# Quantised weights by GpSimd beside the first MLP, and the FFN's input rows by GpSimd with block statistics in PSUM

## The edit

While the MLP runs, VectorE makes only the weights' block statistics; GpSimd makes the ratio and the rounding, with plain two-operand operations, and ScalarE the magnitude and the clamp in three pieces a matrix. The MLP's hidden rows are rectified in place in PSUM and their high part is cast by ScalarE; VectorE only subtracts. The layer norm's row factors come in two parts. Weight tiles are transposed gate, up, down; the low parts of gate and up are VectorE's, and the first two pairs of input rows are quantised between them. In the FFN, pairs 2 to 7 of the input rows get their statistics on VectorE and all the rest on GpSimd; the statistics of the hidden rows lie in PSUM (bank 6), and the down product shares bank 7 with the transposed inputs. The order within a step changes on VectorE, ScalarE and TensorE, and the half-height sixth hidden tile is padded to full height.

```diff
...
         mlp = ExitStack()
-        hid = sb("hid", [P, 2, FH, 2 * P], F32, mlp)
+        beyond_hid = sb("beyond_hid", [P, 2, FH, 2 * P], F32, mlp)
         hT_hi = sb("hT_hi", [P, 2, FH, 2 * P], F32R, mlp)
         hT_lo = sb("hT_lo", [P, 2, FH, 2 * P], F32R, mlp)
-        upd = sb("upd", [P, 2, D], F32, mlp)
+        beyond_hT = sb("beyond_hT", [P, 2, D], F32, mlp)
         mlp.close()
         mlp_w.close()
...
         fm = sb("fm", [P, 2 * D], F32, ffn)
-        fs = sb("fs", [P, 2, 2 * D // BLK], F32, ffn)
...
         fhm = sb("fhm", [P, INTER], F32, ffn)
-        fhs = sb("fhs", [P, 2, INTER // BLK], F32, ffn)
         fhT_hi = sb("fhT_hi", [P, 2, len(FI), P], F32R, ffn)
         fhT_lo = sb("fhT_lo", [P, 2, len(FI), P], F32R, ffn)
         ffn.close()
         att.close()
+        down_of, xt_of = ps[:, 7, 0:D], ps[:, 7, D:2 * D]
+        fhs = ps[:, 6, 0:2 * (INTER // BLK)].rearrange("p (a n) -> p a n", a=2)
...
@@ -369,14 +372,19 @@
             return eng.tensor_tensor(d, bcast(src, 1, HPB), bcast(k_mask[:, 0:HPB], 2, M), ALU.mult)
-        W_LOW = 4 + len(FI)
-        W_ORDER = [(0, g) for g in range(4)] + [(2, g) for g in range(len(FI))] + [(1, g) for g in range(4)]
+        W_LOW = 8
...
             def mlp_split(c, par):
                 for h in range(2):
-                    wait(dve, ml["relu"], 2 * c + h + 1)
+                    wait(dve, ml["high"], 2 * c + h + 1)
                     if h == 0:
                         wait(dve, ml["down"], 2 * (c - 1))
-                    hi, lo, src = (flat(a[:, par, 2 * h:2 * h + 2]) for a in (hT_hi, hT_lo, hid))
-                    split(hi, lo, src).then_inc(ml["split"], 1)
+                    hi, lo = (flat(a[:, par, 2 * h:2 * h + 2]) for a in (hT_hi, hT_lo))
+                    dve.tensor_tensor(lo, ps[:, 2 * par + h], two_parts(hi), ALU.subtract).then_inc(ml["split"], 1)
...
+            def f_stat(v, s):
+                ch.link(dve.tensor_reduce(s[:, 0], v.rearrange("p (g k) -> p g k", k=BLK), AX.X, ALU.max, apply_absolute_value=True))
+                ch.link(dve.tensor_scalar(s[:, 0], s[:, 0], 1.0 / 6.0, 1e-12, ALU.mult, ALU.max))
+                return dve.reciprocal(s[:, 1], s[:, 0])
+            def w_stat(n):
+                dve.wait_ge(ld[("gu", "up", "d")[n]], 16 if n == 2 else 32)
+                w, a, sc = w_parts(n)
+                f_stat(w, sc).then_inc(fw["stat"], 1)
             mlp_split(0, 0)
-            per = 12
-            with dve.Fori(0, 3) as i:
-                ch.loop(i, per)
-                for k in range(2):
-                    mlp_split(2 * i + k + 1, 1 - k)
-                    mlp_residual(2 * i + k)
-            ch.end(3, per)
-            mlp_split(7, 1)
-            mlp_residual(6)
-            mlp_residual(7)
+            dve.wait_ge(ml["weights"], 3)
+            w_stat(0)
+            for c in range(TILES // 2):
+                if c + 1 < TILES // 2:
+                    mlp_split(c + 1, (c + 1) % 2)
+                mlp_residual(c)
+                if c < 2:
+                    w_stat(c + 1)
+                if c == SOON // 2:
+                    aggregate(1, last=SOON)
             barrier(dve, 3)
-            aggregate(1)
+            aggregate(1, first=SOON)
...
+            def f_round(v, a, m, s, between=None):
                 ch.link(dve.scalar_tensor_tensor(out=a, in0=m, scalar=MAGIC, in1=a, op0=ALU.max, op1=ALU.add))
                 ch.link(dve.scalar_tensor_tensor(out=a, in0=m, scalar=MAGIC, in1=a, op0=ALU.max, op1=ALU.subtract))
+                if between is not None:
+                    f_residual(between)
                 return dve.scalar_tensor_tensor(out=v.rearrange("p (g k) -> p g k", k=BLK), in0=a.rearrange("p (g k) -> p g k", k=BLK),
                                                 scalar=-1.0, in1=bcast(s[:, 0], 2, BLK), op0=ALU.mult, op1=ALU.mult)
...
-            def w_ratio(n):
-                dve.wait_ge(ld[("gu", "up", "d")[n]], 16 if n == 2 else 32)
-                f_ratio(*w_parts(n)).then_inc(fw["ratio"], 1)
-            def w_round(n, k):
-                w, a, sc = w_parts(n)
-                dve.wait_ge(fw["mag"], k + 1)
-                f_round(w, a, w, sc).then_inc(fw["quant"], 1)
-            dve.wait_ge(fw["zero"], 1)
-            w_ratio(0)
-            w_ratio(2)
-            w_round(0, 0)
-            w_ratio(1)
-            w_round(2, 1)
-            w_round(1, 2)
-            for at in range(W_LOW, len(W_ORDER)):
+            def w_low(at):
                 dve.wait_ge(fw["hi"], at + 1)
                 (hi, lo), src = w_tile(*W_ORDER[at], at)
-                dve.tensor_tensor(lo, src, two_parts(hi), ALU.subtract)
-            barrier(dve, 4)
+                dve.tensor_tensor(lo, src, two_parts(hi), ALU.subtract).then_inc(fw["lo"], 1)
...
+            def f_xstat(p):
+                wait(dve, fs_["xnorm"], p + 1)
+                wait(dve, fs_["xq"], p - 1)
+                s = fs[:, p % 2]
+                ch.link(dve.tensor_reduce(s[:, 0], fx[:, :].rearrange("p (g k) -> p g k", k=BLK), AX.X, ALU.max, apply_absolute_value=True))
+                ch.link(dve.tensor_scalar(s[:, 0], s[:, 0], 1.0 / 6.0, 1e-12, ALU.mult, ALU.max))
+                dve.reciprocal(s[:, 1], s[:, 0]).then_inc(fs_["xstat"], 1)
             def f_xround(p):
                 wait(dve, fs_["xmag"], p + 1)
                 wait(dve, fs_["xt"], 2 * (p - 1))
-                f_round(fn[:, p % 2], fa[:, :], fm[:, :], fs[:, :, :]).then_inc(fs_["xq"], 1)
+                f_round(fn[:, p % 2], fa[:, :], fm[:, :], fs[:, p % 2]).then_inc(fs_["xq"], 1)
+            for p in range(2):
+                f_xscale(p)
+                w_low(4 * p)
+                w_low(4 * p + 1)
+                f_xround(p)
+                w_low(4 * p + 2)
+                w_low(4 * p + 3)
+            barrier(dve, 4)
...
             def f_hround(t, par):
                 wait(dve, fs_["hmag"], t + 1)
-                f_round(fh[:, par], fha[:, :], fhm[:, :], fhs[:, :, :]).then_inc(fs_["hq"], 1)
+                f_round(fh[:, par, 0:INTER], fha[:, :], fhm[:, :], fhs[:, :, :], t - 1 if t else None).then_inc(fs_["hq"], 1)
             def f_residual(t):
                 wait(dve, fs_["down"], t + 1)
-                dve.scalar_tensor_tensor(out=x_sb[:, t], in0=ps[:, 6, 0:D], scalar=tanh_g[:, 2:3],
+                dve.scalar_tensor_tensor(out=x_sb[:, t], in0=down_of, scalar=tanh_g[:, 2:3],
                                          in1=x_sb[:, t], op0=ALU.mult, op1=ALU.add).then_inc(fs_["res"], 1)
             def f_step(t):
                 f_prod(t, t % 2)
                 f_scale(t, t % 2)
+                if t >= 2:
+                    wait(dve, fs_["res"], t - 1)
+                    moments(t - 2)
                 if t % 2 == 0 and t + 4 < TILES:
-                    f_xscale(t // 2 + 2)
-                if t % 2 and t + 3 < TILES:
-                    f_xround(t // 2 + 2)
+                    f_xstat(t // 2 + 2)
                 f_hround(t, t % 2)
-                if t:
-                    f_residual(t - 1)
-                    wait(dve, fs_["res"], t)
-                    moments(t - 1)
-            for p in range(2):
-                f_xscale(p)
-                f_xround(p)
             for t in range(TILES):
                 f_step(t)
-                if t == EARLY:
-                    aggregate(2, last=EARLY)
-            f_residual(15)
-            wait(dve, fs_["res"], 16)
-            moments(15)
+            aggregate(2, last=EARLY)
+            wait(dve, fs_["res"], TILES - 1)
+            moments(TILES - 2)
+            f_residual(TILES - 1)
+            wait(dve, fs_["res"], TILES)
+            moments(TILES - 1)
             aggregate(2, first=EARLY)
             barrier(dve, 5)
...
+            pool.wait_ge(ml["weights"], 3)
+            def w_ratio(n):
+                w, a, sc = w_parts(n)
+                blocks = lambda v: v.rearrange("p (g k) -> p g k", k=BLK)
+                pool.wait_ge(fw["stat"], n + 1)
+                ch.link(pool.tensor_scalar(sc[:, 1], sc[:, 1], TIES_DOWN, None, ALU.mult))
+                pool.tensor_tensor(blocks(a), blocks(w), bcast(sc[:, 1], 2, BLK), ALU.mult).then_inc(fw["ratio"], 1)
+            def w_round(n):
+                w, a, sc = w_parts(n)
+                blocks = lambda v: v.rearrange("p (g k) -> p g k", k=BLK)
+                pool.wait_ge(fw["mag"], 3 * (n + 1))
+                ch.link(pool.tensor_tensor(a, a, w, ALU.add))
+                ch.link(pool.tensor_tensor(a, a, w, ALU.subtract))
+                pool.tensor_tensor(blocks(w), blocks(a), bcast(sc[:, 0], 2, BLK), ALU.mult).then_inc(fw["quant"], 1)
+            def mlp_rows(part, first, last):
+                inverse_deviation(1, part, first=first, last=last)
+                pool.wait_ge(rs[1], 2 * part - 1)
+                r = slice(first, last)
+                ch.link(pool.tensor_tensor(shift1[:, r], mv[:, 1, r, 0], rstd[:, 1, r], ALU.mult))
```

(197 more changed lines are left out.)

81 lines of the change are left out of this document (34 added, 47 removed).

## The program it belongs to

```python
x = x + tanh(g_xattn[0]) * (relu(out @ W1 + b1) @ W2 + b2)      # out: attention of layer 0

def fp4_quant_dequant(x):            # blocks of 16 along the last dim
    scale = maximum(max(abs(xb), axis=-1, keepdims=True) / 6.0, 1e-12)
    idx = searchsorted(_MID, abs(xb / scale))
    return _GRID[idx] * sign(xb) * scale

def fp4_linear(x, w):
    return einsum('bsk,nk->bsn', fp4_quant_dequant(x), fp4_quant_dequant(w))

gate = fp4_linear(layernorm(x), w_gate)          # w_gate, w_up: 704 x 256
h = silu(gate) * fp4_linear(layernorm(x), w_up)
x = x + tanh(g_ffn[0]) * fp4_linear(h, w_down)   # w_down: 256 x 704
...                                              # layer 1: attention, mixture of experts
```

## The kernel as it stood

| what | before |
|---|---|
| time, median of 3 runs | 720.57 us (720.38 to 720.75) |
| the profiled execution's own time, its span | 721.67 us, 719.9 us |
| VectorE: last moments of the MLP begin | 190.10 us |
| VectorE: weight statistics begin | 191.81 us |
| VectorE: last rounding of weights begins | 221.60 us |
| VectorE: first product of the FFN (line 771) begins | 243.27 us |
| granted TensorE clock, 195 to 220 us | 0.50 |
| granted TensorE clock, 170 to 190 us and 245 to 250 us | 1.00 |
| GpSimd busy, 200 to 250 us | 0.00 us |
| busy over the span: PE, DVE, ACT, POOL | 582.6, 524.5, 344.8, 270.3 us |

### Its profile

How to read it: one execution, slowest core, us unless ns; L and a number is a source line. 1 busy time by engine, 2 the same in 40 slices (tenths; PEclk the granted TensorE clock), 3 DMA queues, 4 the chain that set the end, 5 groups by cost and what they waited for, 6 DMA issues and landing times.

```text
span 719.9 us, 15611 instructions
## 1 busy us (share of the span) xinstructions
PE 582.6 (81%) x5546; PEld 497.4 (69%) x5546; DVE 524.5 (73%) x1115; ACT 344.8 (48%) x869; POOL 270.3 (38%) x282
## 2 busy tenths in 40 slices
PE   6668999899426899999975899997805999999950
PEld 4257787699423788888864788886703899999940
DVE  6458899578996699999882688986578455445537
ACT  2736677432125545554433567764320655555520
POOL 3547787700200000000010468888323455555420
PEclk9999999999856899999997799999855999999995
DMA  8020000030000000000001400000580222222229
GB/s 234 6 66 2 2 3 2 3 120 1 0 0 0 1 1 1 1 1 1 0 1 30 147 2 3 2 2 3 176 292 24 66 74 79 77 74 82 67 74 314
DMA packets 27731, 36.69 MB, mean 51 GB/s; under 512 B 4156, under 2 KB 22397, under 8 KB 27530
## 3 DMA queue, kind: packets, MB, share of 16 engines
q1 hardware_dynamic: 23914, 25.48, 11.0%
q0 software_dynamic: 3744, 10.23, 4.5%
HBM read 26.39 MB, written 9.31 MB: 50 GB/s over the span
## 4 chain that ended last, share of the span: by engine, by line
PE 30%; DVE 26%; issue 5%; DMA 2%; ACT 2%; POOL 1%; SPq 1%; POOLq 0%; DVEq 0%; ACTq 0%
PE ps L1423 8%; PE ps L1424 7%; PE ps L1425 7%; PE ps L1828 2%; DVE fhs L713 2%; DVE fh L771 2%; DVE smax L598 2%; DVE x_sb L950 2%; PE ps L1539 2%; DVE prob L603 2%; DVE fha L722 2%; DMA el_w<-in_L_ffn_W_dram 1%; DVE fh L723 1%; DVE fha L721 1%; PE ps L1508 1%
## 5 line engine op out<-in xcount | busy, mean ns | idle before, releaser
L980 POOL TENSOR_TENSOR rstd<-mv,eps_col 128x4 f32<-128x4 f32 (+3 forms) x9 | 1.8, 203 | 265.4 <-DVE mv L489 265.4
L1017 POOL TENSOR_TENSOR p_lo<-prob,p_hi 128x616 f16<-128x616 f32 x64 | 87.1, 1361 | 4.0
L478 DVE CAST ehT_hi<-ehid 128x512 fp32r<-128x512 f32 x39 | 16.6, 427 | 62.4 <-ACT ehid L1400 62.4
L1172 ACT ACTIVATE prob<-prob 128x616 f32<-128x616 f32 x64 | 46.0, 718 | 29.4 <-DVE prob L603 29.2
L1011 POOL CAST p_hi<-prob 128x616 f16<-128x616 f32 x64 | 44.6, 696 | 40.7 <-ACT prob L1172 40.5
L1081 POOL DMA_INDIRECT y_rows<-rn,dst_row x39 | 38.7, 992 | 56.3 <-DVE rn L931 56.3
L603 DVE TENSOR_TENSOR prob<-ps,smax 128x308 f32<-128x308 f32 x128 | 55.3, 473 | 2.2
L1180 ACT ACTIVATE pT<-ps 128x512 f32<-128x512 f32 (+1 forms) x96 | 46.5, 520 | 19.0 <-PE ps L1524 18.5
L1077 POOL DMA_INDIRECT rn<-x_rows,src_row x39 | 39.6, 1016 | 34.9 <-DVE dst_row L896 23.3
L1539 PEld LDWEIGHTS ps<-vbd_flat,pT 128*128 128x128 f16 x1600 | 43.3, 96 | 12.8 <-ACT pT L1180 7.3
L1539 PE MATMUL ps<-vbd_flat,pT 128*128 128x34 bf16 (+1 forms) x1600 | 46.1, 182 | 5.5 <-DVE x_sb L627 1.6
(11 more groups left out here) (300 smaller groups left out, 1945.3 us busy)
## 6 DMA issues: line engine op xcount, KB each, us to landing
el_w<-in_L_ffn_W_dram SPq DMA_DIRECT2D x16, 512.0 KB, 7.3
eh_w<-y_rows SPq DMA_DIRECT2D x16, 256.0 KB, 5.9
x_sb<-in_x_dram SPq DMA_DIRECT2D x4, 512.0 KB, 8.0
x_rows<-rn SPq DMA_DIRECT2D x4, 512.0 KB, 9.2
out_dram<-x_sb SPq DMA_DIRECT2D x16, 128.0 KB, 3.5
stage<-in_L_xattn_W_dram SPq DMA_DIRECT2D x2, 512.0 KB, 4.0
eb<-in_L_ffn_b_dram SPq DMA_DIRECT2D x1, 1024.0 KB, 9.5
w<-in_L_ffn_w_down_dram SPq DMA_DIRECT2D x1, 704.0 KB, 7.6
```

Of the source, the lines that this page charges most:

```text
L1017: pool.tensor_tensor(p_lo[:, t % 2, c], prob[:, t % 2, c], p_hi[:, t % 2, c], ALU.subtract).then_inc(s["lo"], 1)
L1172: act.activation(prob[:, par, c], prob[:, par, c], ACT.Exp).then_inc(s["exp"], 1)
```

## On the chip

Run time went down by 4.4%.

The changed kernel takes 688.95 us (median of 4 runs, 685.67 to 692.08) against 720.53 us (720.38 to 720.75): a ratio of 0.9561, 95% interval 0.9515 to 0.9607, or 31.6 us less. The profiled execution of the changed kernel has a span of 687.9 us.

The account below looks back on a forecast made before the run. The prediction took VectorE to bound both stretches, weight quantisation after the MLP and the FFN. From 720.6 us it took 19 us for the earlier first product and 7 us over the FFN: 694.6, rounded to 695 us, range 684 to 708.

Parts of the forecast that it names:

- the two terms: Weight quantisation between MLP and FFN, forecast to save 19 us, and the FFN stage, forecast to save some 7 us.
- The first product at 224 us, 19 us earlier: FFN's first product: weight chain beside the MLP on GpSimd brings it from 243.3 us to near 224 us.
- Twelve GpSimd operations: Weight chain beside the MLP: operations of 1,536 columns at about 3.5 us each, 41 us for twelve, starting near 150 us.
- the third matrix: Weight chain on GpSimd: third weight matrix ready near 203 us, the second near 193 us.
- The MLP was to become 4 us longer: First MLP: some 4 us longer, as block statistics (2.7 us each) and ScalarE's extra pieces join it.
- 8.4 us a tile in the FFN, 7 us over the stage: FFN: four operations of a pair leave VectorE, so a tile takes 8.4 us instead of about 8.9 us.
- The loop of rounding, transposing, evicting and magnitudes: FFN hidden tiles: ScalarE's magnitudes come behind the previous tile's evictions, closing a loop estimated at 8.2 us.
- Even steps: FFN, from an even tile's product to the next product: VectorE itself was forecast to need about 8.4 us in even tiles.
- The strongest rival: GpSimd and VectorE reading two SBUF operands: 41 us chain takes 80, FFN rounding stretches, 726 us; chance of slower 0.04.

## Looking back

### Why the prediction was right

The forecast was 695 us (684 to 708); measured were 688.95 us, 31.6 us less than before. Direction and mechanism held. The gain was 5.6 us larger than the forecast 26 us. Each of the two terms came nearer than the parts it was made of, since errors in the parts partly cancelled.

**The main cause is that the quantisation of the three weight matrices no longer stands between the first MLP and the FFN.** Before, VectorE did it alone after the MLP, for 31 us. With all the rest of the change kept and only this work put back there, the way from the MLP's start to the FFN's first product took 102.8 us; with the change it takes 78.0 us, and before it was 100.3 us. That is 24.8 us for this one move, or 22.8 us against the longest of five executions of that code (80.0 us). The kernel as a whole took 0.9905 of the time before with the weights put back, and 0.9561 with the change. The move costs the MLP little, since TensorE sets the MLP's pace (busy 45.4 of 47 us) and the work went to ScalarE and GpSimd, which were busy 13.4 and 0.4 us there before and 34.3 and 30.9 us after.

**The first product at 224 us, 19 us earlier: it came at 221 us, 22.3 us earlier.** Twelve GpSimd operations, scaled from its known ones, were put at 41 us and took 37 us, since those with a broadcast operand took 2.8 us and not 3.5 us. This did not set the product's time: the third matrix was forecast for 203 us, was ready at 199.6 us, and ScalarE came to it only at 207.15 us. The MLP was to become 4 us longer and became 1.9 us longer; with the weight work put back behind it, it took 49.2 us, and the executions that have the weight work in it took 49.1 to 50.4 us. Against this, a term was missing: after the MLP two VectorE operations stood still beside GpSimd for 4.6 us in all. With the MLP's hidden rows in SBUF the MLP ended after GpSimd's weight work; there the two took their usual time, 0.18 and 0.69 us, and the way from the MLP's end to the first product was 24.8 us instead of 28.4 us. The forecast had some 29 us for this way and no such stall, so what it did count was put too long by about 4 us, and the missing stall made up for it: that is luck.

**8.4 us a tile in the FFN, 7 us over the stage: it was 8.2 us and 8.8 us.** The mean was nearly right and its parts were not. The stage before was counted at 8.9 us a tile and measured 8.76 us, so 8.4 us a tile alone would have been 5.4 us over the stage and not 7 us. The loop of rounding, transposing, evicting and magnitudes, put at 8.2 us, took 7.84 us in the steps where GpSimd was idle and VectorE waited for ScalarE's magnitudes. Even steps, which I held to be the long ones at about 8.4 us of full VectorE, took 7.88 us; the odd ones took 8.71 us. There VectorE's first rounding, which reads two SBUF operands, ended 0.75 us behind GpSimd's last operation of a pair. I had ScalarE's order in suspicion; with 1.08 us taken out of its way ahead of that rounding, VectorE came 0.64 us earlier, stood beside GpSimd for 1.79 us, and again ended 0.75 us behind it: the step stayed at 8.72 us. And only half of the 8.8 us comes from GpSimd: with the input rows back on VectorE the FFN took 127.0 us, against 122.6 us with the change and 131.4 us before. The other 4.4 us come from what else changed in the FFN. Of these, 0.96 us are the aggregate, which moved from ahead of the sixteenth product to behind it, and 2.1 us more lie in the last three steps. In these VectorE before the change waited 0.67, 0.69 and 0.37 us for TensorE's down product and then made the moments ahead of the next product; now the wait is gone and the moments lie in the gap before rounding. The place of the residual is not what removed the wait (122.3 us, and no such wait, with the residual put back behind the rounding). The padded sixth tile, the order of ScalarE and TensorE, and the moments in the gap were not separated, so that part is open.

**The strongest rival, that GpSimd and VectorE slow each other: real, and held off by the PSUM operands.** It was judged unlikely at full size on the ground that GpSimd's rows before had been measured beside a busy VectorE. That ground was weak: beside those GpSimd operations (431.11 us, 436.62 us and on, in the trace before) VectorE mostly read PSUM. With the MLP's hidden rows in SBUF the subtraction took 1.93 us instead of 0.68 us on the mean, the MLP grew from 49.6 to 68.5 us, and the kernel took 702.8 us. With the hidden rows' statistics in SBUF the FFN grew from 122.6 to 126.0 us. So VectorE's reading of PSUM is what keeps most of the gain: without it in the MLP, 13 to 15 of the 22.3 us ahead of the FFN are gone. The Trainium skill, "SBUF — State Buffer", section "Who interferes with whom", states the same: VectorE and GpSimd share a port pair under an exclusive lock, and "A DVE instruction with two SBUF inputs contends with a GpSimd instruction that reads SBUF". The traces agree for the GpSimd operations on whole tiles: the subtraction's 1.93 us against 0.68 us, and the ratio's 2.75 us against 0.69 us. They do not agree for GpSimd's power operation on 12 columns, which reads SBUF too: beside it VectorE operations with two SBUF inputs kept their 0.68 and 0.69 us. The page also lists tensor_scalar among the operations that can take the pair; the trace agrees, 2.74 us against 0.18 us, with an end that matches GpSimd's to 0.04 us (197.01 and 196.97 us).

### What to carry to other kernels

Work that sits between two stages on a full engine is worth most of its length (here 23 to 25 of 31 us) if it can go beside the stage before it, onto engines that are idle there; look at the busy table of that stage, not of the span. When the work goes to GpSimd, count the VectorE operations that will run beside it with two SBUF operands, or with one in the form that stalled here (tensor_scalar), and let them read PSUM where it has room; an operation that is long beside GpSimd and ends with GpSimd's, or its own usual time behind it, has been waiting, not working. Where such a wait ends a step, freeing a third engine brings nothing. And compare stages whose ends have not moved: an operation put behind the last mark makes the stretch shorter without being gone.

### What was not expected of the hardware

- A tiny VectorE operation can cost most: a tensor_scalar of 32 columns in SBUF took 2.74 us beside a GpSimd operation of 3.15 us. With its 44 columns in PSUM the same form kept 0.21 us all through the FFN; in SBUF its mean was 0.62 us.
- Not every GpSimd operation does this. Beside GpSimd's power operation on 12 columns (200.33 to 202.63 us) two VectorE operations with both operands in SBUF took their usual 0.68 and 0.69 us, and it was so in two more executions.
- GpSimd waits as well: its ratio over 512 columns took 1.62 us beside VectorE's rounding with two SBUF operands, where the same form with nothing in its way (the last step of a pair) took 1.06 us.
- On GpSimd a tensor_tensor with a broadcast second operand is faster than one with two full operands: 2.82 us against 3.51 us for 1,536 columns.
